# The last five periods of a pipelined attention block and its feed-forward part in a new order, ternary weights in two operations, GpSimd's split of the maxima first

## The edit

The change does five things. On GpSimd, the four operations on the maxima of entry n+1 move to the front of each period, ahead of `rstd`; on TensorE the transpose of the maxima now comes ahead of that of `xh`, and ScalarE's copies follow (`xhT` after `copy_max`, `keep_x2` and `round_xh2`). On TensorE `turn_on` comes ahead of the second half of the values' product. The ternary weights are made in two VectorE operations a matrix instead of four, in periods 25 to 28 instead of 25, 29, 31 and 32. From period 30 on (before: 33) TensorE and ScalarE have explicit lists, in which `down` of a group alternates with `up` of the next from group 0 on (before: from group 2 on), and VectorE's list from period 33 on is new too; the hidden and turned values take other banks. The last `copy_y` goes in two halves.

```diff
-OVERLAP = B + 1
+OVERLAP = B - 2
-TERNARY = {B - LEAD: (0, 0), B - 3: (0, 1), B - 1: (1, 0), B: (1, 1)}
+TERNARY = {B - 7: (0, 0), B - 6: (0, 1), B - 5: (1, 0), B - 4: (1, 1)}
...
-        hbank = [pT[0], pS[0], pS[1], pT[1]]
+        hbank = [pS[0], pS[1], pT[1], pT[0]]
         ybank = [pA, pO]
-        zbank = [pR, pB]
...
@@ GpSimd, period @@
+                m = n + 1
+                if live(T, m):
+                    s = m % 2
+                    after(pool, reduced, T, m, UNITS)
+                    after(pool, max_turned, T, m - 2)
+                    pool.tensor_tensor(npart[:, s, 0], nmax[:, s], zeros[:, 0:H], ALU.add).then_inc(nsplit, 1)
...
                 m, k, s = n + LEAD, n - 4, n % 2
                 which = slice(0 if live(T, k) else 1, 2 if live(T, m) else 1)
...
-                m = n + 1
-                if live(T, m):
-                    s = m % 2
-                    after(pool, reduced, T, m, UNITS)
-                    after(pool, max_turned, T, m - 2)
...
@@ ScalarE, period @@
                 exp(T, n - 1, 2)
-                first_norm(T, n + LEAD)
                 exp(T, n - 1, 3)
-                if isinstance(T, int) and n == B:
-                    gelu(0, [0])
-                m = n + LEAD
-                if live(T, m):
-                    if live(T, n + 1):
-                        after(act, max_turned, T, n + 1)
-                    else:
-                        after(act, xh_turned, T, m)
-                    act.copy(xhT[:, m % 2], proj_bank(T, m)[:, 0:P]).then_inc(xh_copied, 1)
+                first_norm(T, n + LEAD)
+                copy_max(T, n + 1)
...
+                keep_x2(T, n - 3)
+                round_xh2(T, n - 5)
+                m = n + LEAD
+                if live(T, m):
+                    after(act, xh_turned, T, m)
+                    act.copy(xhT[:, m % 2], proj_bank(T, m)[:, 0:P]).then_inc(xh_copied, 1)
                 exp(T, n, 0)
...
+                copy_on(T, n - 2)
                 exp(T, n, 1)
+                copy_o(T, n - 1)
...
@@ VectorE, ternary; period: split_x2 ahead of normalise @@
                 if half == 0:
-                    dve.tensor_scalar(tern[:, 0], w[:, :], wscale[:, 1, i:i + 1], None, ALU.is_gt).then_inc(wstep, 1)
-                    dve.wait_ge(wstep, step + 1)
-                    dve.scalar_tensor_tensor(out=tern[:, 1], in0=w[:, :], scalar=wscale[:, 2, i:i + 1],
-                                             in1=tern[:, 0], op0=ALU.is_lt, op1=ALU.subtract).then_inc(wstep, 1)
+                    dve.tensor_scalar(tern[:, :], w[:, :], wscale[:, 2, i:i + 1], None, ALU.is_lt).then_inc(wstep, 1)
                 else:
-                    dve.tensor_tensor(tern[:, 0], w[:, :], tern[:, 1], ALU.add).then_inc(wstep, 1)
-                    dve.wait_ge(wstep, step + 3)
-                    dve.tensor_tensor(wr[:, i], w[:, :], tern[:, 0], ALU.subtract).then_inc(w_made, 1)
+                    dve.scalar_tensor_tensor(out=wr[:, i], in0=w[:, :], scalar=wscale[:, 1, i:i + 1],
+                                             in1=tern[:, :], op0=ALU.is_gt, op1=ALU.subtract).then_inc(w_made, 1)
...
@@ TensorE, turn_xh, period and the list from period 32 on @@
+                after(pe, max_copied, T, n - LEAD + 1)
                 pe.transpose(proj_bank(T, n)[:, 0:P], xh[:, n % 2], ident[:, :]).then_inc(xh_turned, 1)
...
-                turn_xh(T, n + LEAD)
                 turn_max(T, n + 1)
                 scores(T, n + 2, 2)
                 turn_xh2(T, n - 5)
+                turn_xh(T, n + LEAD)
                 keyed_scores(T, n, 0)
                 scores(T, n + 2, 3)
...
+                turn_on(T, n - 2)
+                probs_v(T, n - 1, 1)
...
-            up(0, [FC - 1])
+            turn_o(0, B - 2)
+            up(0, [0, 1])
+            turn_xh2(0, B - 5)
+            up(0, [2])
+            probs_v(0, B - 1, 1)
+            up(0, [3])
+            turn_on(0, B - 2)
+            up(1, [0])
+            down(0, [0])
+            up(1, [1])
+            down(0, [1])
+            turn_o(0, B - 1)
             project_out(0, B - 2)
-            turn_o(0, B - 1)
-            up(1, [0])
-            turn_xh2(0, B - 4)
-            up(1, [1, 2])
-            turn_on(0, B - 1)
-            up(1, [3])
-            down(0)
-            project_out(0, B - 1)
-            up(2, [0, 1])
+            up(1, [2])
+            down(0, [2])
+            up(1, [3])
+            down(0, [3])
+            turn_xh2(0, B - 4)
...
```

More of the change, by code:

```diff
@@ L155, in build @@
         wr = sb("wr", [P, 2, FF], F32R)
-        tern = sb("tern", [P, 2, FF])
+        tern = sb("tern", [P, FF])
         wsum = sb("wsum", [P, 2])
@@ L212, in proj_bank @@
             return pB if isinstance(T, int) and m < FILL and m % 2 else pA
-        hbank = [pT[0], pS[0], pS[1], pT[1]]
+        hbank = [pS[0], pS[1], pT[1], pT[0]]
         ybank = [pA, pO]
-        zbank = [pR, pB]
         def hidden_bank(g, c):
-            return pA if g == 0 and c == 0 else hbank[c]
+            return pA if (g, c) == (0, 2) else hbank[c]
         x_in = [sem(f"x_in{i}") for i in range(len(XEDGES) - 1)]
@@ L347, in period @@
             def period(T, n):
+                m = n + 1
[4 more added lines that the diff above has]
+                    pool.tensor_tensor(npart[:, s, 0], nmax[:, s], zeros[:, 0:H], ALU.add).then_inc(nsplit, 1)
+                    after(pool, nsplit, T, m, 4, 1)
+                    pool.tensor_tensor(nrest[:, s, 0], nmax[:, s], npart[:, s, 0], ALU.subtract).then_inc(nsplit, 1)
+                    after(pool, nsplit, T, m, 4, 2)
+                    pool.tensor_tensor(npart[:, s, 1], nrest[:, s, 0], zeros[:, 0:H], ALU.add).then_inc(nsplit, 1)
+                    after(pool, nsplit, T, m, 4, 3)
+                    pool.tensor_tensor(npart[:, s, 2], nrest[:, s, 0], npart[:, s, 1], ALU.subtract
+                                       ).then_inc(nsplit, 1)
                 m, k, s = n + LEAD, n - 4, n % 2
@@ L451, in gelu, with copy_y @@
                         act.copy(hhi[:, g % 2, c], hT[:, c]).then_inc(h_rounded, 1)
-            def copy_y(g):
+            def copy_y(g, part=slice(0, GROUP * P)):
                 act.wait_ge(y_done, g + 1)
@@ L457, in copy_y @@
                     act.wait_ge(y_turned, g - 1)
-                act.activation(yT[:, g % 2], ybank[g % 2][:, :], ACT.Identity, bias=b2_col).then_inc(y_copied, 1)
+                act.activation(yT[:, g % 2, part], ybank[g % 2][:, part], ACT.Identity, bias=b2_col).then_inc(y_copied, 1)
             def first_norm(T, m):
@@ L469, in first_norm, with keep_x2, round_xh2, copy_on @@
                                    scale=rstd[:, s, 1:2]).then_inc(xh_made, 1)
-            def period(T, n):
-                exp(T, n - 1, 2)
-                first_norm(T, n + LEAD)
-                exp(T, n - 1, 3)
-                if isinstance(T, int) and n == B:
-                    gelu(0, [0])
-                m = n + LEAD
-                if live(T, m):
-                    if live(T, n + 1):
-                        after(act, max_turned, T, n + 1)
-                    else:
-                        after(act, xh_turned, T, m)
-                    act.copy(xhT[:, m % 2], proj_bank(T, m)[:, 0:P]).then_inc(xh_copied, 1)
-                m = n + 1
+            def keep_x2(T, m):
+                if live(T, m):
+                    after(act, x2_made, T, m)
+                    act.copy(xs[:, entry(T, m), :], x2[:, m % 2]).then_inc(x2_kept, 1)
+            def round_xh2(T, m):
+                if live(T, m):
+                    after(act, xh2_turned, T, m)
+                    act.copy(x2hi[:, bass.ds(entry(T, m) * P, P)], pB[:, 0:P]).then_inc(xh2_rounded, 1)
+            def copy_on(T, m):
+                if live(T, m):
+                    after(act, on_turned, T, m)
+                    act.copy(onT[:, m % 2], pB[:, 0:P]).then_inc(on_copied, 1)
+            def copy_o(T, m):
+                if live(T, m):
+                    after(act, pv_done, T, m, 2)
+                    after(act, o_turned, T, m - 2)
+                    act.copy(oT[:, m % 2], pO[:, 0:2 * P]).then_inc(o_copied, 1)
+            def copy_max(T, m):
                 if live(T, m):
@@ L493, in period @@
                     act.copy(nT[:, s], pAb[0:NPART * H, 0:P]).then_inc(max_copied, 1)
+            def period(T, n):
+                exp(T, n - 1, 2)
+                exp(T, n - 1, 3)
+                first_norm(T, n + LEAD)
+                copy_max(T, n + 1)
                 if isinstance(T, int) and n == -LEAD:
@@ L502, in period @@
                     pad(ka, n + 6, pairs)
-                m = n - 3
+                keep_x2(T, n - 3)
+                round_xh2(T, n - 5)
+                m = n + LEAD
                 if live(T, m):
-                    after(act, x2_made, T, m)
-                    act.copy(xs[:, entry(T, m), :], x2[:, m % 2]).then_inc(x2_kept, 1)
-                m = n - 5
-                if live(T, m):
```

(265 more changed lines are left out.)

## The computation

```python
def _layernorm(x, axis=-1, eps=1e-05): ...
def _ternary(w):
    scale = jnp.maximum(jnp.mean(jnp.abs(w)), 1e-08)
    w_t = jnp.clip(jnp.round(w / scale), -1.0, 1.0)
    return w + jax.lax.stop_gradient(w_t - w)
def xattn(q, k, v, W_q, W_k, W_v, W_o, b_o):       # 16 heads of 8, 32 entries of 128 x 128
    qh, kh, vh = ...                               # einsum('bsd,hdk->hbsk') with W_q, W_k, W_v
    scores = jnp.einsum('hbsk,hbtk->hbst', qh, kh) / jnp.sqrt(8.)
    attn = jax.nn.softmax(scores, axis=-1)
    out = ...                                      # attn @ vh, heads side by side
    return out @ W_o.T + b_o
def ffn(x, W1, b1, W2, b2):                        # 128 -> 512 -> 128
    h = jnp.einsum('bsd,fd->bsf', x, _ternary(W1)) + b1
    h = jax.nn.gelu(h, approximate=False)
    return jnp.einsum('bsf,df->bsd', h, _ternary(W2)) + b2
x = x + jnp.tanh(g_xattn[0]) * xattn(_layernorm(x), ctx_1024, ctx_1024, ...)
x = x + jnp.tanh(g_ffn[0]) * ffn(_layernorm(x), ...)
```

## Baseline

| | us |
|---|---|
| time, median of 3 (lowest to highest) | 243.24 (243.02 to 243.79) |
| profiled execution, its own time | 243.04 |
| its span in the trace | 241.1 |
| TensorE matmul busy in the span | 216.1 (90%) |
| VectorE busy | 196.3 (81%) |
| ScalarE busy | 175.5 (73%) |
| GpSimd busy | 135.2 (56%) |

### Profiler output for the unedited kernel

The page is one execution under the profiler, slowest core; times in us unless marked ns, Lnnn a source line. Parts: engine busy times, 40 slices in busy tenths (PEclk is TensorE's granted clock), DMA queues, the critical chain, the costliest instruction groups (busy, mean ns, idle before and its releaser), DMA issues.

```text
span 241.1 us, 8591 instructions
## 1 busy us (share of the span) xinstructions
PE 216.1 (90%) x2692; PEld 165.3 (69%) x2694; DVE 196.3 (81%) x604; ACT 175.5 (73%) x465; POOL 135.2 (56%) x333
## 2 busy tenths in 40 slices
PE   2984889989999999999999999998998869799973
PEld 1443567878787787887788788786875636378852
DVE  7895588878888788888888888889878567899992
ACT  2433268878888887888888888887877897589871
POOL 6534568766677777677777767785454324300000
PEclk9998599999999999999999999999999999999999
DMA  5957766786565565555655556555300000011214
GB/s 146 317 153 195 213 185 191 204 214 191 161 166 156 160 199 152 169 175 153 179 165 159 175 152 182 167 161 170 106 3 5 6 1 0 0 46 43 88 43 131
DMA packets 41915, 33.05 MB, mean 137 GB/s; under 512 B 28384, under 2 KB 36448, under 8 KB 41888
## 3 DMA queue, kind: packets, MB, share of 16 engines
q1 hardware_dynamic: 41456, 31.86, 45.8%
q10 hardware_dynamic: 432, 0.86, 1.3%
HBM read 23.92 MB, written 8.39 MB: 134 GB/s over the span
## 4 chain that ended last, share of the span: by engine, by line
PE 40%; POOL 17%; issue 16%; DVE 15%; DMA 4%; SPq 3%; ACT 2%; POOLq 1%; DVEq 0%; ACTq 0%
PE pS L819 6%; POOL rstd L356 6%; PE pO L849 6%; PE pT L832 5%; DVE nmax L618 3%; DMA ctx_sb<-ctxT 2%; POOL xh L407 2%; PE pA L917 2%; DMA qa<-nT 2%; PE pR L862 2%; PE pA L895 2%; PE pB L877 2%; SPq L315 2%; POOL nrest L377 2%; POOL npart L375 2%
## 5 line engine op out<-in xcount | busy, mean ns | idle before, releaser
L618 DVE TENSOR_REDUCE nmax<-pS 128x4 f32<-128x512 f32 x128 | 84.7, 684 | 22.1 <-PE pS L819 21.3
L437 ACT ACTIVATE probs<-pT 128x512 f32<-128x512 f32 x128 | 75.9, 598 | 4.0 <-PE pT L832 2.5
L356 POOL TENSOR_TENSOR rstd<-ve,mhalf 128x1 f32<-128x1 f32 (+1 forms) x43 | 28.2, 656 | 59.8 <-DVE ve L646 58.8
L819 PE MATMUL pS<-ka,qa 96*128 96x128 bf16 x512 | 50.1, 222 | 3.7 <-DMA ka<-part_dram 3.3
L832 PE MATMUL pT<-qa,ka 128*128 128x128 bf16 x512 | 49.3, 219 | 1.1 <-DMA qa<-nT 0.8
L849 PE MATMUL pO<-probs,va 128*18 128x128 f32 x1024 | 40.5, 276 | 0.0
L819 PEld LDWEIGHTS pS<-ka,qa 96*128 96x128 bf16 x512 | 35.8, 101 | 5.5 <-DMA ka<-part_dram 3.7
L832 PEld LDWEIGHTS pT<-qa,ka 128*128 128x128 bf16 x512 | 36.7, 98 | 3.1 <-DMA qa<-nT 1.2
L849 PEld LDWEIGHTS pO<-probs,va 128*18 128x18 f32 x1024 | 22.5, 97 | 7.2 <-issue 0.7
L400 POOL TENSOR_TENSOR parts<-rest,zeros 128x256 bf16<-128x256 f32 x29 | 21.0, 725 | 1.6 <-DVE rest L738 1.6
L758 DVE TENSOR_TENSOR hlo<-hT,hhi 128x512 fp32r<-128x512 f32 x32 | 21.2, 686 | 0.0
(11 more groups left out here) (120 smaller groups left out, 469.4 us busy)
## 6 DMA issues: line engine op xcount, KB each, us to landing
qa<-part_dram SPq DMA_DIRECT2D x32, 288.0 KB
ka<-part_dram SPq DMA_DIRECT2D x96, 96.0 KB
part_dram<-parts SPq DMA_DIRECT2D x32, 192.0 KB, 2.7
ctx_sb<-ctxT SPq DMA_DIRECT2D x16, 128.0 KB, 3.5
out<-res SPq DMA_DIRECT2D x7, 256.0 KB, 2.3
xs<-x SPq DMA_DIRECT2D x2, 384.0 KB, 6.3
w_ffn<-W_ffn ACTq DMA_DIRECT2D x1, 514.5 KB, 6.8
qa<-nT SPq DMA_DIRECT2D x32, 12.0 KB
```

What stands on the lines that cost most here:

```text
L356: pool.tensor_tensor(rstd[:, s, which], ve[:, 1 - s, which], mhalf[:, which], ALU.pow).then_inc(rstd_made, 1)
L437: act.activation(probs[:, n % 2, u], pT[u % 2][:, :], ACT.Exp, scale=float(DK) ** -0.5).then_inc(exped, 1)
L618: dve.tensor_reduce(nmax[:, m % 2, u * QUAD:(u + 1) * QUAD], pS[u % 2][:, :].rearrange("p (h s) -> p h s", h=QUAD), AX.X, ALU.max, negate= ...
L819: mm = pe.matmul(pS[u % 2][:, j * P:(j + 1) * P], qa[0:MROW, n % RING, h], ka[0:MROW, n % RING, h], start=True, stop=True)
```

## Expected

TensorE's matmuls were taken to bound the loop, while no engine was full from 180 to 216 us. 243.24 less 4 (early groups), 0.3 (loop) and 0.2 (last copy) gave about 238.7 us, between 235.3 and 243.0.

## On the chip

The kernel now needs 1.3% more time.

The kernel after takes 247.64 us (median of 20 executions, 244.63 to 251.09) against 243.79 us for the kernel before beside it: the ratio is 1.0131, 95% interval 1.0098 to 1.0163, so it is about 3.2 us slower. Its profiled execution took 247.36 us, with a span of 245.3 us.

The account below looks back on a forecast made before the run.

Parts of the forecast that it names:

- TensorE's 6.1 us of idle time around the first groups: From 180 to 216 us, alternating up and down from group 0 fills some two thirds of the wait: about 4 us gained.
- the sum: Whole kernel: 243.24 - 4 - 0.3 - 0.2, about 238.7 us.
- The loop, a gain of 0.3 us: In the loop, maxima no longer wait behind the 656 ns of rstd, against later rstd and xhT: 0.3 us gained.
- The two ternary operations fewer a matrix: Operations of 692 and 682 ns out for each of two matrices free 2.7 us of VectorE; nothing counted beyond the 4 us.
- The strongest other side: Late xhT copy holds up the projection 0.3 us in about 25 periods, 7.5 against 4.5 us gained: some 246 us; slower 0.17.
- The halved last copy, some tenths: At the kernel's end, splitting the last copy was expected to gain some tenths of a us, 0.2 in the sum.

## Afterwards

### Why the prediction was wrong

The main cause of the 3.2 us lost: the new lists make TensorE stand in two places. It waits 2.31 us for one VectorE operation of 0.28 us (the low part of entry 28's second norm), which VectorE's list has behind three that it does not need. Near the end it waits 2.13 us to turn group 6's values, about 0.5 us of it because the values of all groups but the last share one PSUM bank (with another bank 1.6 us remain, for ScalarE's copy). Behind both waits the granted clock fell to half (0.50 from 207 to 209 us and from 237 to 240 us). With that operation moved up and group 6 turned into another bank, the same kernel took 242.96 us, 0.9953 times the kernel before (0.9911 to 0.9995), instead of 1.0131 (1.0098 to 1.0163).

- *That TensorE's 6.1 us of idle time around the first groups would be filled by two thirds, a gain of 4 us, because up and down alternate from group 0 on: this step failed, in size and then in sign.* From 180 to 216 us TensorE was busy for 29.40 us instead of 29.88, and with both waits mended for 30.60, so that 0.7 of the 6.1 us were filled. The new order did bring the early groups forward: `low(1,0)`, the low part of group 1's first piece of hidden values, starts at 202.30 us against 206.54, 4.2 us earlier. But the time was borrowed. The last entries' norms, which the old lists finished among the early groups, were put off: the low part of entry 31 is made at 222.67 us, 9.25 us later than before, on a VectorE that then has the hidden values to split as well. Even with both waits mended `low(2,0)` is 4.2 us ahead (206.44 against 210.61) and `low(4,0)` only 1.0 (218.23 against 219.26): between the two the mended order takes 11.79 us against 8.65, and VectorE, which is late with the last entries' norms there, also stands for 1.9 us for gelu outputs (0.2 us before). The best that this order showed is 0.65 us from the last exponential to the last residual (44.99 against 45.64), not 4.
- *A forecast from busy time could not see the order.* Idle time says how much room there is, not whether the list of the engine that releases a bank comes to that operation in time. The Trainium skill, page "PSUM — Partial Sum Buffer", section "Engine vs sequencer instructions", says that the queues of VectorE, ScalarE and GpSimd are strictly first in, first out; the trace agrees: the input of the late operation was there at 203.57 us, and it ran at 205.72, behind the three that stand ahead of it. The diff showed it: that operation behind `low(1,3)` on one list, `turn_on` of entry 31 early on the other.
- *The clock was left out of the sum.* The rows that the prediction rests on show a granted clock of 1.00, and the sum has no term for a fall. With every list kept, but TensorE running matmuls on constants through the three longest waits, the ratio was 1.0042 (1.001 to 1.0075) instead of 1.0131: by that some 2.2 of the 3.2 us are the half clock behind the waits (each ratio is known to about 0.3%). By the four executions of the kernel after in which the clock held best (a mean of 0.984 or 0.985, 245.64 us against 246.81) it is 1.2 us.
- *The loop, a gain of 0.3 us: small, as forecast, but with the wrong sign.* Between the 24th and the 96th exponential, 18 periods, the new order costs 0.60 us (94.23 against 93.63). TensorE waits there for 1.1 us in all, which it did not before, until ScalarE has copied the maxima out of the bank that `xh` is transposed into; that this is the whole of the 0.60 us was not tried. Between the 96th and the last exponential the new order gains 0.74 us, so that the two together come to nothing. The two ternary operations fewer a matrix were counted as nothing; that part was not tried alone.
- *The strongest other side, 0.3 us in each of 25 periods for the late `xhT`: the time (246 us) was near, the reason wrong.* The projection waited 1.0 us for `xhT` in the whole kernel, and none of it in the loop.
- *The halved last copy, some tenths: right, by one trace each.* From its start to the last residual's end it took 1.88 us (241.01 to 242.89) against 2.09 (236.60 to 238.69).

What stays open: a third wait, 1.2 us of TensorE for the low part of an entry's norm ahead of the next transpose into the same bank, is there in the mended kernel too; moving it was not tried. The gain of the other bank by itself was not separated by the time (1.0105, 1.0054 to 1.0155); that it shortens the wait is seen in two traces (1.6 us in both), and that the clock then held at the end as well. The share of the clock in the loss is known only as a third to two thirds.

### What to carry to other kernels

When lists of several in-order engines are written anew, go through every bank or buffer that two engines hand to each other and compare the place of the releasing operation on its list with the place of the waiting one; a small operation behind a large one that it doesn't need is a wait for the engine that sets the pace. A head start early in a drain is worth only what the deferred work leaves of it at the end, so follow one operation of each group to the last. Where TensorE must wait anyway, count the clock too: here the half clock behind two waits of 2.31 and 2.13 us was a third to two thirds of the loss. Matmuls on constants into free banks held it, in the one execution profiled, when all three long waits were filled; with the 2.31 us wait alone filled no gain showed (1.0144, 1.0063 to 1.0224).

### What the runs showed of the hardware

The granted clock did not fall behind every such wait. The same order of instructions with the same wait of 2.31 us was followed by half clock in one execution (matmuls of 0.63 us) and by full clock in another (0.40 us); with that wait cut to 0.50 us, the clock fell behind a wait of 1.00 us some six microseconds earlier. So the place of the loss differs between executions of lists that are the same around it. The Trainium skill, page "TensorE: Matmul & The Clock Gate", section "What's actually happening", says that the clock has just two states and that the number of slow matmuls at a kernel's start differs between runs of the same kernel. On the states the traces agree, with 0.50 or 1.00 granted (in between only where a stretch holds a change); the difference between runs they show in the middle of the kernel, in the two outcomes of the 2.31 us wait.
